# All values of the fourth attention computed ahead: 64 products in the first routed layer in place of 48

### Which function is being tuned?

```python
x = x + attention0(layernorm(x), ctx)      # 16 heads of 64
x = x + experts0(layernorm(x))             # 8 experts, top 2: the first routed layer
x = x + attention1(layernorm(x), ctx)      # 1 head of 256, mask
x = x + ffn1(layernorm(x))
x = x + attention2(layernorm(x), ctx)      # 16 heads of 16, mask
x = x + experts2(layernorm(x))
x = x + attention3(layernorm(x), ctx)      # 16 heads of 64
x = x + experts3(layernorm(x))

def attention3(x, context, Wq, Wk, Wv, Wo):
    q = (x @ Wq).reshape(B, N, 16, 64)         # B = 2, N = 512
    k = (context @ Wk).reshape(B, M, 16, 64)   # M = 1024, width 256
    v = (context @ Wv).reshape(B, M, 16, 64)
    sim = einsum('bihd,bjhd->bhij', q, k) * 64 ** -0.5
    out = einsum('bhij,bjhd->bihd', softmax(sim), v)
    return out.reshape(B, N, 1024) @ Wo
```

### What was edited?

The units ahead become 64: `V` units for all 8 tiles of tokens. The 33 units from the 32nd on, not 17, now come after the last expert tile. In attention 3 both fills of values (the one before the first phase and the one in pair 3) are gone, with the loads of the value weights. The load of a phase's values brings all 8 tiles (512 KB, not 256 KB), with one semaphore for each batch element.

```diff
--- before.py
+++ after.py
@@ -70,7 +70,7 @@
         self.projections = [("Q", c) for c in range(nc)] + [("K", c, n) for c in range(nc) for n in range(SK // N)] \
             + [("V", j) for j in range(SKT * self.cols // N)]
         if given:
-            self.projections = [("Q", 0), ("V", 1)]
+            self.projections = [("Q", 0)]
         self.schedule = fills
 
     def banks_of(self, engine, s):
@@ -118,8 +118,7 @@
         ((2, 0), ("O1",)), ((2, 1), ("V", 0)), ((2, 2), ("R0",)), ((3, 1), ("V", 1))]
 QUAD = [((0, 1), ("O0",)), ((0, 2), ("R1",)), ((1, 1), ("Q", 0)), ((2, 1), ("K", 0, 0)), ((3, 1), ("K", 0, 1)),
         ((4, 1), ("O1",)), ((5, 1), ("V", 0)), ((6, 1), ("V", 1)), ((6, 2), ("R0",))]
-GIVEN = [((0, 1), ("O0",)), ((0, 2), ("R1",)), ((1, 1), ("Q", 0)), ((2, 1), ("O1",)), ((2, 2), ("R0",)),
-         ((3, 1), ("V", 1))]
+GIVEN = [((0, 1), ("O0",)), ((0, 2), ("R1",)), ((1, 1), ("Q", 0)), ((2, 1), ("O1",)), ((2, 2), ("R0",))]
 SINGLE = [(0, ("O0",)), (0, ("Q", 0)), (0, ("R1",)), (0, ("Q", 1)), (1, ("K", 0, 0)), (1, ("K", 0, 1)),
           (1, ("K", 1, 0)), (1, ("K", 1, 1)), (2, ("O1",)), (2, ("V", 0)), (2, ("R0",)), (2, ("V", 1)),
           (3, ("V", 2)), (3, ("V", 3))]
@@ -184,9 +183,9 @@
         by_slot = nc.dram_tensor("by_slot", (SLOT_TILES * P, D), F32, kind="Internal").ap()
         result_by_slot = nc.dram_tensor("result_by_slot", (SLOT_TILES * P, D), F32, kind="Internal").ap()
 
-        AHEAD, STAGES = 48, 4
+        AHEAD, STAGES = 64, 4
         k_ahead = [nc.dram_tensor(f"k_ahead{b}", (8, P, SK), F32, kind="Internal").ap() for b in range(B)]
-        v_ahead = [nc.dram_tensor(f"v_ahead{b}", (8, P, 4 * P), F32, kind="Internal").ap() for b in range(B)]
+        v_ahead = [nc.dram_tensor(f"v_ahead{b}", (8, P, SKT * P), F32, kind="Internal").ap() for b in range(B)]
         ahead_stored = [sem(f"ahead_stored{i}") for i in range(STAGES)]
 
         with nc.Block() as block:
@@ -354,7 +353,7 @@
                 qk_cols = slice(0, cols if att.given else 2 * cols)
                 if att.given:
                     k_loaded = shared("att_k_loaded")
-                    v_loaded = shared("att_v_loaded")
+                    v_loaded = [shared(f"att_v_loaded{b}") for b in range(B)]
                     k_raw = sb(nm + "_k_raw", [P, SK], F32, own)
                     V = sb(nm + "_V", [P, B, SKT, cols], F32, own)
 
@@ -377,8 +376,8 @@
 
                 def load_v(sp, g, b):
 
-                    sp.dma_start(V[:, b, 0:4, :], v_ahead[b][g].rearrange("p (t c) -> p t c", t=4)
-                                 ).then_inc(v_loaded, 16)
+                    sp.dma_start(V[:, b, :, :], v_ahead[b][g].rearrange("p (t c) -> p t c", t=SKT)
+                                 ).then_inc(v_loaded[b], 16)
 
                 def first_of_all(sp):
                     if att.parted:
@@ -386,7 +385,8 @@
                     if att.given:
                         load_k(sp, 0, 0)
                         load_v(sp, 0, 0)
-                    load_w(sp, 0)
+                    if not att.given:
+                        load_w(sp, 0)
                     sp.dma_start(wo[:], a[nm + "_wo"][0]).then_inc(wo_loaded, 16)
                     if first:
                         first_loads(sp)
@@ -509,9 +509,10 @@
                                 sp.dma_start(wo[:], a[nm + "_wo"][ph[1] + 1]).then_inc(wo_loaded, 16)
                             if kind == "first" or kind == "mid" and ph[2] == 2:
 
-                                sp.wait_ge(fill_taken, fills_before(att, ph, att.index(kind, ("V", 1)) + 1))
                                 g = 1 if kind == "first" else ph[1] + 2
-                                load_w(sp, g)
+                                if not att.given:
+                                    sp.wait_ge(fill_taken, fills_before(att, ph, att.index(kind, ("V", 1)) + 1))
+                                    load_w(sp, g)
                                 sp.wait_ge(w_split, g + 1)
                                 load_wqk(sp, g + 1)
                             if kv and kind == "first":
@@ -519,7 +520,8 @@
                                 kv.load(sp, 0, xn)
 
                         phases(phase, sp)
-                        sp.wait_ge(w_loaded, 16 * loads * (G + 1))
+                        if not att.given:
+                            sp.wait_ge(w_loaded, 16 * loads * (G + 1))
                         sp.wait_ge(wqk_loaded, 16 * (G + 2))
                     elif G > 1:
 
@@ -565,7 +567,7 @@
                                 pe.wait_ge(x_split, KT)
                             elif att.parted and ph[0] == "mid" and ph[2] == 1:
                                 pe.wait_ge(w_split, ph[1] + 2)
-                            if f[1] == 0:
+                            if f[1] == 0 and not att.given:
 
                                 if k is None:
                                     pe.wait_ge(w_loaded, 16 * loads)
@@ -664,7 +666,9 @@
                         pe.wait_ge(evacuated[0], count(ph, steps, half * (hf + 1)))
                         pe.wait_ge(evacuated[1], count(ph, steps, half * (hf + 1)))
                         if att.given and hf == 0:
-                            pe.wait_ge(v_loaded, count(ph, 16, 16))
+                            kind, i, c = ph
+                            times = {"first": 1, "last": G}[kind] if kind != "mid" else i + c
+                            pe.wait_ge(v_loaded[0 if kind == "first" or c == 2 else 1], times * 16)
                         if not (ph[0] == "first" and hf == 0):
                             pe.wait_ge(o_taken, count(ph, 2, hf))
 
@@ -1931,7 +1935,7 @@
                 self.high, self.split = sem("ahead_w_high"), sem("ahead_w_split")
                 self.ready, self.taken = sem("ahead_ready"), sem("ahead_taken")
                 self.units = [("K", g, b, n) for g in range(8) for b in range(B) for n in range(SK // N)] \
-                    + [("V", hf, b, t) for b in range(B) for t in range(4) for hf in range(2)]
+                    + [("V", hf, b, t) for b in range(B) for t in range(SKT) for hf in range(2)]
 
             def begin(self):
                 self.raw = sb("ahead_raw", [P, KT, 8 * P], F32, self.own)
@@ -1996,7 +2000,7 @@
                         nc.scalar.dma_start(k_ahead[b][gh][:, nt * N:(nt + 1) * N], self.stage[:, i, :]
                                             ).then_inc(ahead_stored[i], 16)
                     else:
-                        dst = v_ahead[b][4 * gh:4 * gh + 4].rearrange("g p (t c) -> p g t c", t=4)
+                        dst = v_ahead[b][4 * gh:4 * gh + 4].rearrange("g p (t c) -> p g t c", t=SKT)
                         nc.scalar.dma_start(dst[:, :, nt, :], self.stage[:, i, :].rearrange("p (g c) -> p g c", g=4)
                                             ).then_inc(ahead_stored[i], 16)
 
```

### What does the profiler show before the change?

One profiled execution on the slowest core, in us unless ns is written; L12 is line 12 of the kernel. 1 busy time (PEld: TensorE's weight loads), 2 busy tenths in 40 slices (PEclk: granted clock), 3 DMA queues, 4 the chain that ended last, 5 costly groups with the idle time before them and its releaser, 6 DMA issues. The chain is left out here.

```text
span 2457.4 us, 41183 instructions
## 1 busy us (share of the span) xinstructions
PE 2084.0 (85%) x14394; PEld 1584.6 (64%) x14395; DVE 1253.7 (51%) x2357; ACT 966.8 (39%) x1760; POOL 319.7 (13%) x360
## 2 busy tenths in 40 slices
PE   5999999998897796589898864489999994988964
PEld 3777777776786365456665543367777773788964
DVE  5565556553223345477777752266666664421111
ACT  3544545452333123256665621255555553110100
POOL 1111111112002000001100001111121112200002
PEclk9999999999999998789999976699999996999987
DMA  2400000004425200000000002211111101402232
GB/s 68 128 10 10 10 10 10 10 10 166 144 90 154 105 1 3 29 9 1 11 10 1 3 1 94 92 39 33 36 32 34 45 24 64 164 5 96 99 114 64
DMA packets 80812, 124.45 MB, mean 51 GB/s; under 512 B 10794, under 2 KB 62002, under 8 KB 77234
## 3 DMA queue, kind: packets, MB, share of 16 engines
q1 hardware_dynamic: 63832, 100.34, 12.4%
q10 hardware_dynamic: 13056, 12.59, 1.5%
q0 software_dynamic: 3840, 10.49, 1.3%
HBM read 91.27 MB, written 32.11 MB: 50 GB/s over the span
## 5 line engine op out<-in xcount | busy, mean ns | idle before, releaser
L682 PE MATMUL psum<-ident,L_prob 128*128 128x128 f32 x3136 | 422.6, 278 | 36.9 <-ACT L_probT L885 30.5
L682 PEld LDWEIGHTS psum<-ident,L_prob 128*128 128x128 f32 x3136 | 352.6, 142 | 139.1 <-issue 68.7
L953 DVE TENSOR_REDUCE L_negmax<-psum 128x1 f32<-128x1024 f32 x256 | 301.6, 1220 | 255.3 <-PE psum L641 255.3
L823 ACT ACTIVATE L_prob<-psum,L_negmax 128x1024 f32<-128x1024 f32 x256 | 283.5, 1111 | 289.8 <-DVE L_negmax L953 289.8
L656 PE MATMUL psum<-L_probT,L_V 128*64 128x256 f32 (+2 forms) x3200 | 349.3, 390 | 6.2 <-ACT L_probT L885 6.2
L641 PE MATMUL psum<-L_K,L_Q 64*128 64x512 f32 (+1 forms) x2048 | 293.4, 415 | 15.5 <-ACT L_prob L823 7.8
L1104 DVE COPY L_probT<-psum 128x512 f32<-128x512 f32 x392 | 258.2, 686 | 86.6 <-PE psum L682 82.8
L656 PEld LDWEIGHTS psum<-L_probT,L_V 128*64 128x64 f32 (+2 forms) x3200 | 188.6, 131 | 148.2 <-issue 67.5
L885 ACT COPY L_probT<-psum 128x512 f32<-128x512 f32 x392 | 214.9, 581 | 167.1 <-PE psum L682 167.1
L641 PEld LDWEIGHTS psum<-L_K,L_Q 64*128 64x128 f32 (+1 forms) x2048 | 179.8, 186 | 77.8 <-issue 29.8
L823 ACT ACTIVATE L_prob<-L_prob,L_negmax 128x1024 f32<-128x1024 f32 x128 | 147.1, 1149 | 161.1 <-DVE L_negmax L973 155.4
(11 more groups left out here) (333 smaller groups left out, 2667.5 us busy)
## 6 DMA issues: line engine op xcount, KB each, us to landing
L3f_up_sb<-in_L3f_up SPq DMA_DIRECT2D x8, 1888.0 KB
k_ahead<-ahead_stage ACTq DMA_DIRECT2D x32, 256.0 KB, 5.3
L0f_up_sb<-in_L0f_up SPq DMA_DIRECT2D x8, 1024.0 KB
L_k_raw<-k_ahead SPq DMA_DIRECT2D x16, 512.0 KB, 3.4
L3f_down_sb<-in_L3f_down SPq DMA_DIRECT2D x8, 944.0 KB
v_ahead<-ahead_stage ACTq DMA_DIRECT2D x16, 256.0 KB, 4.4
L_mraw<-in_L_mask SPq DMA_DIRECT2D x2, 2048.0 KB, 10.3
L_V<-v_ahead SPq DMA_DIRECT2D x16, 256.0 KB, 2.6
```

The source lines that it names most:

```text
L682: last = nc.tensor.transpose(TR[i][:, j * P:(j + 1) * P], prob[:, s % att.probs, kt * P:(kt + 1) * P], ident[:])
L823: nc.scalar.activation(prob[:, s % att.probs, :], src, ACT.Exp, bias=negmax[:, s:s + 1], accum_out=sums[:, s:s + 1]).then_inc(prob_ready, 1)
L953: nc.vector.tensor_reduce(negmax[:, s:s + 1], SPAN[s % 2], AX_X, ALU.max, negate=True).then_inc(max_ready, 1)
```

### How long did it take before?

| what | value |
|---|---|
| time, median of 3 runs | 2471.51 us (2470.83 to 2471.78) |
| the profiled execution's own time | 2459.19 us |
| its span in the trace | 2457.4 us |
| TensorE matmul busy over the span | 2084.0 us (85%) |
| VectorE, ScalarE, GpSimd busy | 1253.7, 966.8, 319.7 us |
| TensorE busy from 1700 to 1900 us (attention 3) | 200.00 of 200.00 us, granted clock 1.00 |
| TensorE busy from 760 to 790 us (end of the first routed layer) | 26.90 of 30.00 us, granted clock 1.00 |

### What was expected?

The prediction took TensorE to bound both places, or come to. It summed +20.7 us for added units and -14.9 for removed fills to +5.8, took 5.5, and forecast 2477 us, range 2471 to 2481.

### What happened to the run time?

Run time stayed within half a per cent, up by 0.23%.

The changed kernel takes 2476.22 us (median of 20 runs), the kernel before, run beside it, 2470.71 us (20 runs). The ratio is 1.0023, with a 95% interval from 1.0012 to 1.0033: a loss of about 5.5 us.

What follows compares the result with a forecast made beforehand.

Steps and rivals of the forecast that it cites:

- the new units lie bare behind the last expert tile: End of first routed layer: the gather hides none of the 16 added units beyond the last wait; cost 20 to 21 us.
- the landing of the last store: End of first routed layer: last store lands about 4.4 us after issue, replacing VectorE's adds as the norm's last wait.
- a fill is worth 0.93 us of the path and not the 1.8 us that it holds TensorE: Attention 3, between two sets of transposes: removing a fill turns 3.68 us into 2.75, giving back 0.93 us.
- the rival, a price in proportion to the work: Half-fill experiment, attention 3: half a fill costs 0.47 us, a group takes 53.5 us, the whole 7 us under; no chance given.
- the last of the 16 fills, the one before the first phase, is worth the same 0.93 us: Start of attention 3: this fill was taken at the same price as the others, 16 giving about 15 us.
- the 14.9 of the prediction: Attention 3: the us given back by removing all 16 fills of values, at 0.93 us each.
- the doubled loads of values cost nothing: Attention 3: the doubled loads have most of a phase to land, so they add 0 us.
- the two terms: Added units at the end of the first routed layer, +20.7 us, and removed fills in attention 3, -14.9 us.
- The strongest way to the other side: Attention 3: TensorE regains whole fills, about 1.8 us each, 29 against 21 us; 2463 us; faster by over 0.2%: 0.06.

### Why was the prediction right?

The main cause of the measured loss: 16 products of values (6 matmuls each) were moved to the end of the first routed layer, where nothing hides them and they cost 19.5 us, out of slots of attention 3 in which half of their time was hidden behind VectorE's copies, so that only about 13.5 us came back. With the added units alone the kernel took 18.8 us more (ratio 1.0076); with the fills of attention 3 taken away alone, 13.3 us less (ratio 0.9946); both together 5.5 us more (ratio 1.0023).

- **That the new units lie bare behind the last expert tile** held. The prediction put their cost at 20 to 21 us, 20.7 in its sum. Measured were 46.84 - 27.35 = 19.49 us from the first copy there to the next norm. The steps were right (16 of 1.36 us, 21.76 us); the landing of the last store was taken at the 4.4 us that the stores took beside the gather, or a little under that, and it was 2.2 us. The gather had ended some 19 us earlier; stores beside it, from 776 to 788 us, had taken 3.5 to 5.5 us. This term was 1.2 us too high.
- **That a fill is worth 0.93 us of the path and not the 1.8 us that it holds TensorE** held to the hundredth in the phases. The reason is the pair of PSUM banks: after 8 transposes of probabilities VectorE copies both banks out, 1.28 us, and the next 8 transposes need them. The fill of values took up that time; without it, TensorE waits. The waits of the changed kernel on TensorE from 1660 to 2000 us, 13 phases, show it, with the line, what it waited for, total us, times and longest:

```profile
PE psum L686 <- DVE L_probT L1108: 7.3, 13, 0.6
```

  That is 0.56 us a phase. A fill holds TensorE for 1.78 us and its removal gave back 0.93; of the 0.85 us between, 0.12 more lie in the second set of transposes (1.09 us from its start to the scores, 0.97 with the fill), and the rest in the spacing between the sets. With half of the products of each fill left out, all of the gain came (52.63 us for a group of two phases, 52.53 with no fill, 54.40 with a whole one), which the rival, a price in proportion to the work, put at 53.5.

  The Trainium skill, "Perfetto Trace Analysis", section Matmuls, says that independent groups of matmuls should rotate through PSUM banks so that the copy out of one overlaps the matmuls of the next. The trace agrees: with two banks for each set and no other product between the sets, the second set waits 0.57 us.
- **That the last of the 16 fills, the one before the first phase, is worth the same 0.93 us** was not borne out. From the first query product of attention 3 to the first load of `wo` in the loop it took 85.32 us before and 83.80 after, 1.52 less, where the two fills of phases inside this stretch alone give 1.87: for the fill ahead of the first phase -0.35 us is left. In the kernel with attention 3 changed alone the same stretch took 85.33 us, which leaves -1.88. So neither execution shows a gain, and how much is lost is not known from two that differ by 1.5 us. Attention 3 gained 13.62 us in place of the 14.9 of the prediction.
- **That the doubled loads of values cost nothing** held: they land in 3.3 us, and no wait for them is in the trace.
- **The sum**: the two terms were 1.2 and 1.3 us too high with opposite signs, so that they cancelled, which was luck; +5.8 us were worked out and 5.5 measured. The strongest way to the other side, that TensorE gets back the whole time of a fill (29 us), is excluded by the kernel with attention 3 changed alone, whose interval ends at a gain of 0.73%, 18 us.

How firm this is: the 19.5 us at the end of the routed layer and the 0.93 us for each fill inside the phases are read from traces in which they repeat to 0.1 us, and the start of attention 3 does not repeat so well; the total of 5.5 us is no larger than what untouched stretches differ by in single executions, and only 20 runs of each kernel show it in the times.

### What carries over to other kernels?

A fill placed between two uses of the same PSUM banks is worth only what it takes beyond the copy that empties them: before moving it, look for a place in the same trace where the slot is empty, and compare the distance between the neighbours, not the busy time. At the target ask what is still running there: once VectorE's last adds were done nothing but the units was, so each further unit cost its whole 1.36 us. A move pays when the price at the target is under the price at the source, here 1.22 us (19.5 / 16) against 0.93. With half of the products of each fill left out the kernel took as long a group as with none (52.63 and 52.53 us), so the half that fits into the wait is nearly free where it is. An estimate from these numbers, which no run tested: moving only the other half, 8 units, would cost 8 x 1.36 = 10.9 us less the 2.3 us by which 21.76 exceeds 19.49, so 8.6 us, and give back about 13, a gain where the whole move was a loss.

### What was not expected of the hardware?

**The clock of the first scores went with the fill ahead of them.** Ahead of the first phase of attention 3 the first scores (12 matmuls) took 1.67, 1.65 and 1.67 us in the three kernels that have a fill of values before them (the one before, the one with the units alone, the one with half fills), and 2.93 us in both that have none. TensorE from the first query product on, in the kernel before, by the view of windows (stretch, length, busy time and instructions of TensorE, its weight loads, VectorE, ScalarE and GpSimd, granted clock, DMA share, GB/s):

```profile
1593.36:1597.90 4.54, 3.76 (x13) 2.67 (x14) 1.12 (x2) 0.71 (x1) 2.61 (x3) 0.62 0.00 0
1597.90:1602.90 5.00, 2.86 (x23) 2.09 (x21) 2.04 (x3) 0.09 (x1) 0.96 (x1) 1.00 0.48 157
```

and in the changed kernel:

```profile
1617.50:1622.00 4.50, 2.90 (x6) 1.79 (x6) 1.12 (x2) 0.67 (x1) 2.53 (x3) 0.50 0.00 0
1622.00:1627.00 5.00, 2.93 (x12) 1.97 (x12) 0.93 (x1) 0.00 (x0) 0.99 (x1) 0.50 0.52 199
```

The first scores in the timeline, in the kernel before and in the changed one:

```profile
1599.88 1.67 PE L641 MATMUL psum<-L_K,L_Q 64*128 64x512 f32 x12 [0.78 <-DVE L_V L1017]
```

```profile
1623.14 2.93 PE L643 MATMUL psum<-L_K,L_Q 64*128 64x512 f32 x12 [2.74 <-POOL L_Q L1157]
```

With the fill, TensorE went on to products after the query product, and the clock rose from 1.2 to 2.4 GHz (0.50 to 1.00) ahead of the scores; without it, TensorE waited 2.74 us for GpSimd's split of the query and stayed at 1.2. The scores began 0.88 us earlier (5.64 us after the first query product, not 6.52) and took 1.26 us more. The Trainium skill, "TensorE: Matmul & The Clock Gate", Part 1, says that the place of the rise varies between runs of one kernel and should not be fitted to a count of matmuls. The trace agrees in so far as the clock of like work differs between executions a little further on: the third scores, in the changed kernel and in the one with attention 3 changed alone, neither of which has a fill, took

```profile
1636.87 1.65 PE L643 MATMUL psum<-L_K,L_Q 64*128 64x512 f32 x12
```

```profile
1617.72 2.88 PE L644 MATMUL psum<-L_K,L_Q 64*128 64x512 f32 x12
```

For the first scores, five executions, one of each kernel, can't exclude chance either; they split by the fill without exception.

**Attention 1 after the longer end.** It took 150.33 and 150.57 us in the two kernels with 64 units and 145.38, 146.96 and 146.99 in the three with 48. One place where the clock differs are the second 10 us behind its norm; the changed kernel, and then the one with attention 3 changed alone:

```profile
821.71:831.71 10.00, 7.30 (x8) 2.35 (x8) 2.10 (x4) 0.00 (x0) 0.00 (x0) 0.50 0.88 334
```

```profile
804.72:814.72 10.00, 5.95 (x12) 2.03 (x12) 2.85 (x5) 0.46 (x1) 0.00 (x0) 1.00 0.91 343
```

The granted clock there was 0.50 in both kernels with 64 units and 1.00 in two of those with 48, but 0.66 in the third, the kernel before, whose attention 1 was the shortest of all: this stretch alone does not account for the difference.

Attention 2 went the other way (444.08 and 442.67 us against 446.71, 446.99 and 450.58), so the three stretches from attention 1 to attention 2 together took 658.35 and 658.05 us with 64 units and 655.79, 660.09 and 663.67 with 48: no loss is left in the sum. Whether the longer work ahead sets the clock of attention 1, or the time at which it starts does, was not tried and stays open.
